# Attention tiles moved from units 5–36 to 22–53 of an FFN loop, and 44 weight pieces split by VectorE instead of GpSimd

**Profile.** The page is one execution under the profiler, slowest core; times in us unless marked ns, Lnnn a source line. Parts: engine busy times, 40 slices in busy tenths (PEclk is TensorE's granted clock), DMA queues, the critical chain, the costliest instruction groups (busy, mean ns, idle before and its releaser), DMA issues. The chain is left out here.

```text
span 1006.7 us, 20795 instructions
## 1 busy us (share of the span) xinstructions
PE 891.1 (89%) x8228; PEld 851.1 (85%) x8228; DVE 664.0 (66%) x922; ACT 444.3 (44%) x878; POOL 627.2 (62%) x603
## 2 busy tenths in 40 slices
PE   2888769909799988899989899999999999999995
PEld 2778769809688888899889889999999999999995
DVE  6555368828569778889988888888786333433331
ACT  4657555323234243353434434445443445444441
POOL 4366577328687788778888887446464445645433
PEclk9999979959798998999999999999999999999998
DMA  9999976855945658977898868556666473555320
GB/s 316 188 343 358 373 257 215 235 186 152 272 113 139 213 115 196 340 267 249 277 314 278 287 216 262 198 172 190 244 194 183 84 203 63 79 150 133 59 31 1
DMA packets 98511, 204.94 MB, mean 204 GB/s; under 512 B 23840, under 2 KB 62256, under 8 KB 94320
## 3 DMA queue, kind: packets, MB, share of 16 engines
q0 software_dynamic: 35776, 75.42, 28.9%
q1 hardware_dynamic: 47920, 68.67, 22.5%
q10 hardware_dynamic: 14720, 59.52, 16.2%
HBM read 132.37 MB, written 77.22 MB: 208 GB/s over the span
## 5 line engine op out<-in xcount | busy, mean ns | idle before, releaser
L626 PE MATMUL ps_low<-xT_hi,wf 128*128 128x256 f32 x880 | 254.6, 289 | 10.5 <-DMA b1f<-b 6.3
L730 PE MATMUL ps_o<-wf,g_hi 128*128 128x256 f32 x880 | 256.8, 292 | 0.8 <-DVE yb L1044 0.8
L565 ACT ACTIVATE g_sb<-ps_low,b1f 128x256 f32<-128x256 f32 x440 | 181.5, 473 | 170.5 <-PE ps_low L628 169.8
L731 PE MATMUL ps_o<-wf,g_hi 128*128 128x256 f32 x880 | 251.2, 286 | 0.0
L732 PE MATMUL ps_o<-wf,g_lo 128*128 128x256 f32 x880 | 250.7, 285 | 0.0
L627 PE MATMUL ps_low<-xT_lo,wf 128*128 128x256 f32 x880 | 249.9, 284 | 0.0
L410 POOL DMA_INDIRECT out<-yb,meta_all x78 | 138.2, 1772 | 179.3 <-DVE yb L1047 113.2
L628 PE MATMUL ps_low<-xT_hi,wf 128*128 128x256 f32 x880 | 249.8, 284 | 0.0
L626 PEld LDWEIGHTS ps_low<-xT_hi,wf 128*128 128x128 f32 x880 | 170.2, 193 | 14.5 <-DMA b1f<-b 7.6
L730 PEld LDWEIGHTS ps_o<-wf,g_hi 128*128 128x128 f32 x880 | 169.9, 193 | 5.7 <-DVE yb L1044 1.0
L627 PEld LDWEIGHTS ps_low<-xT_lo,wf 128*128 128x128 f32 x880 | 170.3, 193 | 0.0
(11 more groups left out here) (171 smaller groups left out, 1406.8 us busy)
## 6 DMA issues: line engine op xcount, KB each, us to landing
wsp<-hl POOLq DMA_DIRECT2D x64, 512.0 KB, 5.7
mem<-decay_d ACTq DMA_DIRECT2D x32, 1024.0 KB, 6.3
wf<-wsp SPq DMA_DIRECT2D x64, 512.0 KB, 6.3
rec<-rec_d ACTq DMA_DIRECT2D x32, 640.0 KB, 8.6
raw<-w_all POOLq DMA_DIRECT2D x72, 256.0 KB, 6.5
rec_d<-mem SPq DMA_DIRECT2D x8, 2048.0 KB, 8.7
res<-x SPq DMA_DIRECT2D x8, 512.0 KB, 10.2
xs<-g_sb SPq DMA_DIRECT2D x8, 512.0 KB, 7.8
```

The lines of the kernel that those rows point to most:

```text
L565: act.activation(g_sb[:, j, :], low[:, j // 2, (j % 2) * U:(j % 2 + 1) * U], ACT.Gelu_apprx_tanh, bias=b1f[:, j:j + 1]).then_inc(gelu_done, 1)
L626: pe.matmul(dst, lh, rh, start=(k == 0), stop=False)
L730: pe.matmul(dst, g_hi[p][:, j, own], wh, start=(j == 0 and m == 0), stop=False)
L731: pe.matmul(dst, g_hi[p][:, j, own], wl, start=False, stop=False)
```

**Old kernel.**

- median of 3 runs: 1018.4 us (1017.88 to 1019.73)
- profiled execution: 1008.63 us, span 1006.7 us
- granted clock, mean of the span: 0.951
- PE / DVE / ACT / POOL busy: 891.1 / 664.0 / 444.3 / 627.2 us
- first and last `xT_lo` of the 55 units start at: 132.1 and 974.3 us
- late plain units: `ps_x` turned at: 937.72, 949.45, 961.17 us (11.7 us a unit)
- DVE for one unit: `xT_lo`, `g_lo`, `yb` or `res`: 691 ns; 2 x 1325 ns; about 1 us

**Reference program.**

```python
xn = _layernorm(x)
# attention: 16 heads of 16; q, k, v projections; k normalised; rho = (1-lam)*gamma per head and step
S = r * S + (1.0 - r) * einsum('bhv,bhk->bhvk', v_t, k_t)
y_t = einsum('bhv,bhvk->bhk', q_t, S)            # then einsum('btd,ed->bte', out, Wo)
# FFN: one shared expert and 8 routed ones, D_MODEL 256, D_FF 1024, TOP_K 2
h = gelu(x @ w1.T + b1);  return h @ w2.T + b2
acc = acc + we[:, None] * _ffn(xf, w1, b1, w2, b2)   # for each routed expert, weight zero outside the top 2
return x + attn(xn) + shared_out + acc
```

**Change tried.**

1. `A0` goes from 5 to 22: attention runs beside units 22 to 53.
2. GpSimd splits 28 pieces ahead of its loop and none in it. The other 44 are split by DVE at the end of each shared unit's turn (3, 1, 3, 2, 1, 4, then 3 each). Their loads (256 KB) and stores (512 KB) are issued by SP, two buffers each.
3. The 16 DMAs that spread the products are issued two at a time beside units 4 to 11, on the same SP queue, and the clearing of `out` (now all of it, 4 MB) behind unit 12.
4. All eight attention results are added to `out` by accumulating DMAs, each between two units' row additions; before, two were plain stores. The last now comes ahead of the last unit's row addition.

```diff
-A0 = 5
-EARLY = (NS - A0) // NC
-ADD_AT = A0 + NT + 1
+A0 = NS + 6
+PIECES = 8
+SPLIT = 28
+SPLITS = (3, 1, 3, 2, 1, 4) + (3,) * (NS - 6)
...
@@ sync
+            def load_piece(n):
+                if n < PIECES * (NE + 1):
+                    wait(sp, w_split, n - 1)
+                    sp.dma_start(raw_part(n), piece_of(n)).then_inc(later_in[n % 2], 16)
...
-            for a in range(KD):
-                for h in range(HH):
-                    sp.dma_start(to_head[h][:, :, R_P + a * P:R_P + (a + 1) * P],
-                                 of_head[a * HH + h].unsqueeze(1).broadcast_to([NT, DK, P])).then_inc(prod_spread, 16)
-            sp.wait_ge(h_ps, 4 * (A0 + 2))
-            sp.dma_start(out_tiles[:, NC * EARLY:NT, :], ...).then_inc(out_cleared, 16)
+            load_piece(SPLIT)
+            load_piece(SPLIT + 1)
+            n = SPLIT
+            for i, pieces in enumerate(SPLITS):
+                if i == 1:
...
+                for _ in range(pieces):
+                    sp.wait_ge(w_split, n + 1)
+                    sp.dma_start(wsp[(n - PIECES) // PIECES, n % PIECES], hl[n % 2][:, :].bitcast(F32)).then_inc(
+                        later_stored[n % 2], 16)
+                    load_piece(n + 2)
+                    n += 1
+                if i == 4:
+                    sp.wait_ge(rows_stored, 32)
+                if 4 <= i < 12:
+                    for a, h in heads[2 * (i - 4):2 * (i - 3)]:
+                        sp.dma_start(to_head[h]...).then_inc(prod_spread, 16)
+                if i == 12:
+                    sp.dma_start(out_tiles[:, :, :], ...).then_inc(out_cleared, 16)
...
@@ gpsimd
-                    pool.dma_start(out_tiles[:, NC * b:NC * (b + 1), :], res[...]).then_inc(out_stored, 16)   # b < EARLY
-                wait(pool, added, 32 * (ADD_AT + 2 * (b - EARLY) - 1 - NS))
+                wait(pool, added, 32 * (A0 + NC * (b + 1) - NS))
...
-                wait(pool, summed, 16 * min(max(0, (NS + 1 + k - ADD_AT) // 2 + 1), B - EARLY))
+                wait(pool, summed, 16 * max(0, min(B, (NS + k - A0) // NC)))
...
-            for n in range(3 * PIECES):
+            for n in range(SPLIT):
                 split(n)
...
-                more = 3 if i < 5 else 1 if i < 13 else 2
-                for n in range(piece, min(piece + more, PIECES * (NE + 1))):
-                    split(n)
...
@@ vector
+            def split(n):
+                m = n - PIECES
+                if n == SPLIT:
+                    dve.wait_ge(w_split, SPLIT)
+                dve.wait_ge(later_in[n % 2], 16 * ((n - SPLIT) // 2 + 1))
+                if n < SPLIT + 2:
+                    dve.wait_ge(w_stored[m % 2], 16 * (m // 2))
+                else:
+                    dve.wait_ge(later_stored[n % 2], 16 * ((n - SPLIT) // 2))
+                dve.tensor_copy(hl[n % 2][:, 0:PW], raw[n % 2][:, :]).then_inc(w_cast, 1)
+                dve.wait_ge(w_cast, n + 1)
+                dve.tensor_tensor(hl[n % 2][:, PW:2 * PW], raw[n % 2][:, :], hl[n % 2][:, 0:PW].bitcast(F32),
+                                  ALU.subtract).then_inc(w_split, 1)
...
+                if i < NS:
+                    for n in range(SPLIT + sum(SPLITS[:i]), SPLIT + sum(SPLITS[:i + 1])):
+                        split(n)
                 if t is not None:
                     state(t)
```

More of the change, by code:

```diff
@@ L33 @@
 NU = NS + NR
-A0 = 5
-EARLY = (NS - A0) // NC
-ADD_AT = A0 + NT + 1
+A0 = NS + 6
+PIECES = 8
+SPLIT = 28
+SPLITS = (3, 1, 3, 2, 1, 4) + (3,) * (NS - 6)
 MU = 4
 MC = -(-NR // MU)
-PIECES = 8
 PW = 512
@@ L211, in layer_kernel @@
         raw_in, w_stored = sems("raw_in0", "raw_in1"), sems("w_stored0", "w_stored1")
+        later_in, later_stored = sems("later_in0", "later_in1"), sems("later_stored0", "later_stored1")
         w_cast, w_split, b1_in, b2_in = sems("w_cast", "w_split", "b1_in", "b2_in")
@@ L226, in layer_kernel @@
         yT_ready, out_ps, res_done = sems("yT_ready", "out_ps", "res_done")
-        summed, out_stored = sems("summed", "out_stored")
+        summed = sem("summed")
         def states_before(t):
@@ L237, in wait, with piece_of, raw_part @@
                 eng.wait_ge(signal, count)
+        def piece_of(n):
+            e, q = divmod(n, PIECES)
+            if q < PIECES // 2:
+                return w_all[e, :, 0:KD * FF].rearrange("p (k f) -> p k f", k=KD)[:, :, q * U:(q + 1) * U]
+            return w_all[e, :, q * PW:(q + 1) * PW]
+        def raw_part(n):
+            if n % PIECES < PIECES // 2:
+                return raw[n % 2][:, :].rearrange("p (k f) -> p k f", k=KD)
+            return raw[n % 2][:, :]
         def tile_of(i):
@@ L288, in _ @@
             of_head = prod_d.rearrange("(n k) t -> k n t", k=H)
             to_head = rec_d.rearrange("n (h r) w -> h n r w", r=DK)
-            for a in range(KD):
-                for h in range(HH):
-                    sp.dma_start(to_head[h][:, :, R_P + a * P:R_P + (a + 1) * P],
-                                 of_head[a * HH + h].unsqueeze(1).broadcast_to([NT, DK, P])).then_inc(prod_spread, 16)
-            sp.wait_ge(h_ps, 4 * (A0 + 2))
-            sp.dma_start(out_tiles[:, NC * EARLY:NT, :], zeros[:, 0, :].unsqueeze(1).broadcast_to(
-                [P, NT - NC * EARLY, D])).then_inc(out_cleared, 16)
+            heads = [(a, h) for a in range(KD) for h in range(HH)]
@@ new lines, in _ @@
+            load_piece(SPLIT)
[3 more added lines that the diff above has]
+                if i == 1:
+                    sp.wait_ge(rT_cleared, 1)
+                    sp.dma_start(decay_d.rearrange("(g r) t -> r g t", g=NG), rTs.rearrange("p (g t) -> p g t", g=NG))\
+                        .then_inc(rows_stored, 16)
+                    sp.wait_ge(PT_ready, NG)
+                    sp.dma_start(prod_d.rearrange("(g r) t -> r g t", g=NG), PTs.rearrange("p (g t) -> p g t", g=NG))\
+                        .then_inc(rows_stored, 16)
+                for _ in range(pieces):
[8 more added lines that the diff above has]
+                    for a, h in heads[2 * (i - 4):2 * (i - 3)]:
+                        sp.dma_start(to_head[h][:, :, R_P + a * P:R_P + (a + 1) * P],
+                                     of_head[a * HH + h].unsqueeze(1).broadcast_to([NT, DK, P])).then_inc(
+                            prod_spread, 16)
+                if i == 12:
+                    sp.dma_start(out_tiles[:, :, :], zeros[:, 0, :].unsqueeze(1).broadcast_to([P, NT, D])).then_inc(
+                        out_cleared, 16)
@@ L300, in _, with piece_ready @@
+            def piece_ready(n):
+                if n + PIECES < SPLIT:
+                    sp.wait_ge(w_stored[n % 2], 16 * (n // 2 + 1))
+                else:
+                    sp.wait_ge(later_stored[n % 2], 16 * ((n + PIECES - SPLIT) // 2 + 1))
             sp.wait_ge(slots_ready, 1)
@@ L307, in _ @@
                     n = (e - 1) * PIECES + q
-                    sp.wait_ge(w_stored[n % 2], 16 * (n // 2 + 1))
+                    piece_ready(n)
                     sp.wait_ge(h_ps, first + q)
@@ L324, in _ @@
             sp.wait_ge(added, 32 * NR)
-            sp.wait_ge(summed, 16 * (B - EARLY))
+            sp.wait_ge(summed, 16 * B)
         @block.gpsimd
@@ L329, in load_raw @@
             def load_raw(n):
[L330 to L339, removed]
+                if n < SPLIT:
+                    wait(pool, w_split, n - 1)
+                    pool.dma_start(raw_part(n), piece_of(n)).then_inc(raw_in[n % 2], 16)
             def split(n):
@@ L405, in add_rows @@
                 wait(pool, added, 32 * k)
-                wait(pool, summed, 16 * min(max(0, (NS + 1 + k - ADD_AT) // 2 + 1), B - EARLY))
-                if k == 0:
-                    pool.wait_ge(out_stored, 16 * EARLY)
+                wait(pool, summed, 16 * max(0, min(B, (NS + k - A0) // NC)))
                 for h in range(2):
@@ L419, in _ @@
             pool.wait_ge(kp_cleared, 2)
-            tile, piece = 0, 3 * PIECES
+            tile = 0
             for i in range(NU + 1):
@@ L437, in _ @@
                     tile = min(tile + 4, NT)
-                more = 3 if i < 5 else 1 if i < 13 else 2
-                for n in range(piece, min(piece + more, PIECES * (NE + 1))):
-                    split(n)
-                piece = min(piece + more, PIECES * (NE + 1))
                 if i == NS + 1:
@@ L444, in _ @@
                 b, c = divmod(i - A0 - 1, NC)
-                if c == 0 and 1 <= b <= EARLY:
+                if c == 0 and 1 <= b <= B:
                     add_sequence(b - 1)
-                b, c = divmod(i - ADD_AT, 2)
-                if c == 0 and 0 <= b < B - EARLY:
-                    add_sequence(EARLY + b)
                 if i > NS:
```

**Forecast.** PE was taken to bound the loop, except where something starves it. Gains of −66 and costs of +38 gave −28, about −32 with a better clock in the shared units: 986 us, range 960 to 1008.

**After the run.** The edit cost 2.0% of the run time.

The changed kernel took 1038.78 us (median, 1038.14 to 1038.97) against 1018.14 us before: ratio 1.0201, 95% interval 1.0184 to 1.0219. It is slower, clear of the noise; the interval lies on both sides of 2%, so it isn't settled that it is more than that. The time is outside the predicted range of 960 to 1008 us, on the other side of the kernel before.

A forecast was written before the change was run, and what follows sets the result against it.

The forecast's parts named there:

- The wait of 26.5 us at the start of attention goes away, and all tiles run at 15.9 us: Attention: PE's wait behind ScalarE at its start goes, −26; 21 tiles beside GpSimd's splits reach the faster pace, −40.
- The splits on VectorE: Shared units: DVE waits for the third piece, about 13 us against 11.7 a unit; half the excess plus routing steps, +14.
- the adverse case: Shared units: every piece load lands as late as the spreads, 11.5 us; 16 × 6.5 = +104, about 1056 us; slower 0.05.
- The clearing of 4 MB in the same queue: SP's queue: the clearing of out, 29.5 us for 3 MB before, now stands ahead of piece loads, +10.
- The first routed expert's weights come late: Unit 16: SP can load the first expert's weights only after the last split, just when they are wanted, +12.
- A better clock in the shared units: Shared units: a better clock takes the summed change from −28 to about −32 us.
- The end: End of the kernel: the last accumulating DMA comes ahead of the last rows, +2.

**Why the prediction was wrong.**

**The main cause.** The change took away what it was to take away, but the stretch of shared units without attention, where VectorE now splits the weights, got slower by more. Its 17 intervals from one unit's start to the next took 289.8 us where those without attention in the kernel before took 204.7: +85.1, against −68.7 where attention runs. VectorE does three splits a unit through two buffers, and TensorE's next unit stands behind VectorE in program order, so every late landing of a 256 KB load or a 512 KB store stops all. Over eight of these units two kinds of transfers in short rows hold the same DMA engines: 16 spreads of the products (256 KB each, rows of 512 bytes), and GpSimd's 64 scatters of routing rows (rows of 8 bytes, 64 KB in all). The loads then took a median 9.9 us instead of 4.0, and the eight intervals 158.2 us where plain ones are 93.8. Without the spreads there they took 125.1 us, without the scatters 131.0, with neither 97.0: the two causes add up to 61.2 of the 64.4 us. Late landings by themselves were not new: from 200 to 300 us four such loads of the kernel before took a median 9.4 us, but GpSimd waited for them, and PE did not stand behind it.

**Step by step.**

- *The wait of 26.5 us at the start of attention goes away, and all tiles run at 15.9 us: −66.* Right. The 32 intervals with attention took 512.6 us instead of 581.3, −68.7; a tile took 16.0 us and no wait at the start is left.
- *The splits on VectorE cost +14 in the shared units.* This is the step that failed. It sized VectorE's wait by the median landing of the whole span, 6.5 us, allowed for shorter ones, and counted half the excess. It measured +64.4 in eight intervals alone. Two things were missed. The spreads were not counted as traffic beside the loads, though the change puts them exactly there; only their landing time served as a size, in the adverse case. The scatters weren't seen at all: the diff doesn't touch them, but it empties GpSimd's loop, so that the 64 are issued within 82 us instead of 144 us, and now beside VectorE's loads, where before they stood between GpSimd's own splits. Leaving them out gave 27.2 us back; whether the same 64 at the old pace would have cost less was not run.
- *The adverse case: loads land as late as the spreads, 11.5 us, 18 us a unit, 1056 us.* Late landings that hold every turn are what came, though the case didn't say what would make them late. The median load landed at 9.9 us there and the eight intervals were 19.8 us each; but it lasted for eight units and not sixteen. The sum of that case was loose too: 18 less 11.7 is 6.3 and not 6.5 us, and it left out the prediction's own +24 for the clearing, the first expert and the end; with them it gives about 1077 us against the 1038.8 measured, so its nearness to the result is in part luck. A chance of 0.05 was far too small for something of which the trace had the parts: the 11.5 us stood in its rows, and in the kernel before a 256 KB load already took 7.0 us between 226 and 400 us (median of ten).
- *The clearing of 4 MB in the same queue: +10.* The clearing was issued at 362.7 us and took 15.6 us to land; in that interval VectorE stood 12.3 us for a piece, and it took 19.8 us, +8.1. Right in size by this reading; no run had the clearing elsewhere.
- *The first routed expert's weights come late: +12.* The interval took 30.3 us, +18.6: 12.7 us of wait for the weights, 2.4 for the bias, and 3.5 that no wait names. Right in kind, too small. In the kernel without spreads and scatters there, with four of the eight weight pieces also loaded ahead of the last splits, the interval was still 27.3 us, as the bias, issued behind them, was then waited for 8.0 us.
- *A better clock in the shared units: −4.* It didn't come: over the 16 shared units the granted clock was 0.88 after and 0.89 before. In the stretch with the longest waits, 204 to 290 us, it was 0.78, and 0.98 in the kernel without spreads and scatters. Over the span it was 0.944, from 0.951.
- *The end: +2.* It took +9.8. Attention now runs up to unit 53, which puts about 4 us between the last turning and the last result; and the last sequence's accumulating DMA must land before the last rows may be added.

The end in the chain of waits of the changed kernel (start, length, what; the last line is the issue of the last rows):

```profile
1018.38 2.72 DMA out<-yb,meta_all
...
1021.66 5.93 DMA out<-res
...
1028.45 1.65 POOL out L434
```

The last rows were ready at 1022.65 us and were issued 5.8 us later.

**On the queue.** Moved from SP's queue to ScalarE's, with the same transfers beside the same units, the spreads left the eight intervals at 152.7 us (158.2 from SP), so it is mainly the DMA engines' time that they take and not a place in a queue. The Trainium skill says the same in *DMA: Bandwidth & Descriptors*, "Issuing engines are not separate DMA queues": transfers of all issuing engines run on the same 16 DMA engines and interleave. By that rule the spreads would have been a charge on the piece loads from the first; the trace agrees, also in that the rows of `xg`, on ScalarE's queue, went from 2.7 to 14.4 us.

**What is left open.** Two buffers a stage were kept in every run, so what more of them would hide is not known. How a scatter of 1 KB comes to cost the transfers beside it that much was not measured by itself. The Trainium skill gives, in *DMA: Bandwidth & Descriptors*, "Specifications", 512 bytes as the least transfer for full rate, with a read-modify-write below it; the scatters write 8 bytes a row, and no run here separates that from their mere number of packets.

**What to carry to other kernels.**

A freed engine issues its remaining DMAs as fast as it can: when work is taken out of an engine's loop, list what else stands in that loop and where it will land. Price a DMA wait that is put on the critical engine by the landing in its own stretch, together with everything the change puts beside it, never by a median over the span; here the span's median stayed at 6.3 us while the stretch that counted had 9.9. And the two buffers here hid a landing of 4 us but not one of 10: moving the split to another place in the turn gained nothing, taking both kinds of short-row transfers out of the stretch gave nearly all of its loss back.

**What was unexpected of the hardware.**

Transfers in very short rows cost far more than their bytes. The 64 scatters (8 bytes a row) move 64 KB together and cost 27.2 us over eight units; taking them away raised what the core moves from 204 to 290 us from 137 to 199 GB/s (and the matmuls done in that time from 386 to 528) at about the same busy share of the DMA engines (0.73 and 0.70), while the median landing of the 256 KB loads from 200 to 300 us fell from 9.9 to 8.0 us.
